# Filters of 4 heads and then of 12, head 0's rows split ahead of its strip, and the routing table made in heads 9 to 15

**Trace summary.** The page is one execution under the profiler, slowest core; times in us unless marked ns, Lnnn a source line. Parts: engine busy times, 40 slices in busy tenths (PEclk is TensorE's granted clock), DMA queues, the critical chain, the costliest instruction groups (busy, mean ns, idle before and its releaser), DMA issues.

```text
span 1276.1 us, 22957 instructions
## 1 busy us (share of the span) xinstructions
PE 1193.6 (94%) x6284; PEld 1049.3 (82%) x6285; DVE 806.5 (63%) x676; ACT 282.5 (22%) x288; POOL 198.6 (16%) x103
## 2 busy tenths in 40 slices
PE   0899799998999996999999999999998999999996
PEld 0789799998999995888888888888887887888884
DVE  7686377864676554987636766543639829918930
ACT  2343233222232221111111111111111111111110
POOL 2400000000000001221222222222221222221320
PEclk9999899999999997999999999999999999999998
DMA  6366767688987774987757777664747847756431
GB/s 169 116 217 221 230 211 250 227 263 251 265 266 234 231 237 135 260 219 193 197 132 189 196 186 188 158 167 110 181 130 195 208 121 184 197 135 166 117 75 44
DMA packets 154809, 238.36 MB, mean 187 GB/s; under 512 B 14098, under 2 KB 112530, under 8 KB 154770
## 3 DMA queue, kind: packets, MB, share of 16 engines
q1 hardware_dynamic: 90866, 134.60, 40.4%
q10 hardware_dynamic: 63904, 103.31, 27.1%
HBM read 170.46 MB, written 70.03 MB: 188 GB/s over the span
## 4 chain that ended last, share of the span: by engine, by line
PE 82%; DMA 7%; DVE 5%; issue 3%; POOL 1%; ACT 1%; SPq 0%; DVEq 0%; ACTq 0%; POOLq 0%
PE prod_ps L1075 56%; PE prod_ps L993 22%; PE turned_ps L966 4%; DMA x_dram<-x_in 3%; DMA x_in<-in_x_dram 3%; DVE wt L825 1%; DVE wt L821 1%; DVE turned L816 1%; POOL big L369 0%; ACT t_split L428 0%; POOL big L368 0%; POOL big L367 0%; DVE x_in L796 0%; PE turned_ps L959 0%; DVE raw L814 0%
## 5 line engine op out<-in xcount | busy, mean ns | idle before, releaser
L1075 PE MATMUL prod_ps<-wt,u_split 128*128 x3312 | 754.7, 390 | 18.0 <-ACT u_split L487 11.7
L1075 PEld LDWEIGHTS prod_ps<-wt,u_split 128*128 128x128 f32 x3312 | 624.0, 188 | 148.4 <-issue 18.9
L993 PE MATMUL prod_ps<-t_split,u_split 128*128 128x400 f32 (+7 forms) x2304 | 378.6, 321 | 0.6 <-DVE u_split L788 0.4
L993 PEld LDWEIGHTS prod_ps<-t_split,u_split 128*128 128x128 f32 x2304 | 365.0, 191 | 10.8 <-issue 0.8
L375 POOL TENSOR_TENSOR u_split<-plain,u_split 128x1024 fp32r<-128x1024 f32 x69 | 176.6, 2559 | 1010.8 <-ACT u_split L487 1010.8
L883 DVE STREAM_TRANSPOSE plain<-xn 128x1024 f32<-128x1024 f32 x69 | 84.9, 1231 | 190.8 <-POOL u_split L375 184.5
L494 ACT COPY res<-prod_ps 128x1024 f32<-128x1024 f32 x69 | 70.0, 1015 | 605.6 <-PE prod_ps L1075 605.6
L825 DVE TENSOR_TENSOR wt<-turned,wt 128x2048 f32 (+1 forms) x64 | 167.3, 2613 | 9.0 <-DVE wt L821 9.0
L796 DVE COPY_PREDICATED x_in<-reach,prod_ps 128x912 f32<-128x912 int32 x64 | 78.8, 1231 | 138.3 <-PE prod_ps L993 137.7
L816 DVE STREAM_TRANSPOSE turned<-raw 128x2048 f32<-128x2048 f32 x64 | 148.0, 2312 | 2.2
L428 ACT CAST t_split<-strip 128x1024 fp32r<-128x1024 f32 x64 | 67.1, 1048 | 292.1 <-PE prod_ps L993 275.6
(11 more groups left out here) (157 smaller groups left out, 111.2 us busy)
## 6 DMA issues: line engine op xcount, KB each, us to landing
raw<-in_L_cond_weight_dram SPq DMA_DIRECT2D x256, 256.0 KB, 5.3
xn<-x_dram ACTq DMA_DIRECT2D x138, 256.0 KB, 3.6
out_dram<-res ACTq DMA_DIRECT2D x138, 256.0 KB
x_in<-in_x_dram SPq DMA_DIRECT2D x64, 512.0 KB, 4.4
strip<-kpad_dram SPq DMA_DIRECT2D x64, 512.0 KB, 5.0
x_dram<-x_in ACTq DMA_DIRECT2D x64, 512.0 KB, 4.8
kpad_dram<-kmat SPq DMA_DIRECT2D x4, 64.0 KB, 2.6
c_sb<-in_L_cond_C_dram SPq DMA_DIRECT2D x1, 32.0 KB, 2.1
```

The source lines that it names most:

```text
L993: ins = T.matmul(acc[:, lo:hi], u[:, lhs, m, :], t[:, rhs, lo - P * m:hi - P * m], start=(m == 0 and (lhs, rhs) == (0, 0)), stop=last, ski ...
L1075: ins = T.matmul(prod_ps[:, s, HALF * half:HALF * half + HALF], u_split[s][:, lhs, c, :], wt[:, bass.ds(at_buf + at_w, HALF)], start=(c == ...
```

**Old kernel.**

- time, median of 3 (range): 1279.5 us (1276.26 to 1284.0)
- the profiled execution's own time: 1277.81 us
- its span: 1276.1 us
- TensorE, VectorE, ScalarE, GpSimd busy: 94%, 63%, 22%, 16%
- convolutions, second stage (TensorE busy, L993 and L1075): 378.6 us, 754.7 us
- TensorE's waits for rows of x (L966), 7 times: 16.2 us, the longest 7.1 us
- TensorE busy, 20 to 40 us and 40 to 60 us: 7.07 us, 17.27 us of 20 us each
- TensorE's granted clock, 60 to 80 us and 140 to 160 us: 0.91, 0.83

**Computes.**

```python
# x: (128, 64, 1024); length, adapter: (128,); weight: (16, 1024, 1024)
dtA = A * exp(log_dt)[:, None]                  # A = -exp(log_A_real) + 1j * A_imag, 64 heads x 64 states
Ct = C * (exp(dtA) - 1) / A
K = 2 * einsum('hn,hnl->hl', Ct, exp(dtA[:, :, None] * arange(1024))).real   # one filter of 1024 taps per head
y = causal_convolution(x, K) + x * D[:, None]   # per head, by FFT in the reference
x = x + y * (arange(1024) < length[:, None])[:, None, :]
x = x + einsum('bsi,boi->bso', x, weight[adapter])   # each batch row with the matrix of its adapter
```

**Change tried.** The filters are made in five groups: heads 0 to 3, heads 4 to 15, and three of 16 as before. Both early groups are made ahead of the first convolution, and the second is stored after the strips of heads 0 and 1 have been asked for. Head 0's rows are turned as soon as the constants are there, and split ahead of the factors (ScalarE) and within them (VectorE). The work on the routing table is cut into six steps that VectorE does behind heads 9 to 14, and its products on TensorE stand ahead of the convolutions of heads 12 and 14, in the idle buffer of turned rows.

```diff
-GROUPS = 4
-GH = H // GROUPS
+BOUNDS = (0, 4, 16, 32, 48, 64)
+GROUPS = len(BOUNDS) - 1
+GH = 16
...
-        FIRST, OTHERS = slice(0, GH), slice(GH, H)
+        PARTS = (slice(0, BOUNDS[1]), slice(BOUNDS[1], BOUNDS[2]), slice(BOUNDS[2], H))
+        LAST = len(PARTS) - 1
...
-        FILTERS_AT = {9: 1, 10: 2, 11: 3}
+        FILTERS_AT = {9: 2, 10: 3, 11: 4}
+        STARTS_AT, TILES_AT = 12, 14
...
@@ SyncE
                 sp.wait_ge(k_stored[0], 16)
-                for s in range(UNROLL):
+                for s in range(BUFS):
                     load_strip(s, s)
+                store_filters(1)
+                for s in range(BUFS, UNROLL):
+                    load_strip(s, s)
+
+                sp.wait_ge(k_stored[1], 16)
...
@@ GpSimd
-            for hs in (FIRST, OTHERS):
-                if hs == OTHERS:
+            for part, hs in enumerate(PARTS):
+                if part == LAST:
                     pool.wait_ge(u_low, 1 + FREE)
...
@@ ScalarE
-            decay(FIRST, 2)
-            for i, g in enumerate(PHASE):
-                sine(FIRST, g, 3 + i)
-            copy_filters(0)
+            rows_high(0, 0)
+            for part in range(LAST):
+                decay(PARTS[part], 2 * part + 2)
+                for i, g in enumerate(PHASE):
+                    sine(PARTS[part], g, 3 + 3 * part + i)
+                copy_filters(part)
...
@@ VectorE
+            own_phases(0)
             dve.wait_ge(long_counted, 1)
...
             for step in STEPS_OF_FACTORS:
                 step(0)
+            own_phases(1)
+            sine_phase(1)
+            add_skip(0)
+            cosine_phase(1)
+            second_phase(1)
+            rows_low(0, 0)
+            for step in STEPS_OF_FACTORS[3:]:
+                step(1)
...
+            dve.wait_ge(routed, 1)
+            go(V.tensor_copy(col[13], cols_ps[0:NA, 0:1]))
+            V.tensor_copy(route[:, :], route_ps[:, :]).then_inc(route_taken, 1)
+            dve.wait_ge(route_taken, 1)
+            add_skip(1)
...
+                for h, step in ((STARTS_AT - 3, count_tiles), (STARTS_AT - 2, add_up_slots), (STARTS_AT - 1, pick_slots),
+                                (STARTS_AT, take_starts), (TILES_AT - 1, place_pieces), (TILES_AT, take_tiles)):
+                    meanwhile[h].append(step)
...
@@ TensorE
             pe.wait_ge(consts_ready, 1)
...
+            turn_head(0, 0, 0, 0)
...
+            def find_starts(free_ps, h):
+                pe.wait_ge(u_low, h + 1 + FREE)
                 pe.wait_ge(tiles_counted, 1)
                 pe.wait_ge(picked_ready, 1)
-                T.matmul(cols_ps[0:NA, 1:2], before[0:NA, 0:NA], cols[0:NA, 0:1], start=True, stop=True
-                         ).then_inc(starts_made, 1)
-
+                T.matmul(free_ps[0:NA, 0:1], before[0:NA, 0:NA], cols[0:NA, 0:1], start=True, stop=True)
                 for i, v in enumerate((scal[:, 2:3], ones[:, 0:1])):
-                    T.matmul(rows_ps[0:1, SLOTS * i:SLOTS * i + SLOTS], v, picked[:, :], start=True, stop=True)
+                    ins = T.matmul(free_ps[0:1, HALF + SLOTS * i:HALF + SLOTS * i + SLOTS], v, picked[:, :],
+                                   start=True, stop=True)
+                ins.then_inc(starts_made, 1)
+
+            def find_steps(free_ps, h):
+                pe.wait_ge(u_low, h + 1 + FREE)
                 pe.wait_ge(at_tile_ready, 1 + PIECES)
                 for k in range(1 + PIECES):
-                    ins = T.matmul(tiles_ps[0:1, :], ones[0:NA, 0:1], at_tile[0:NA, TILES * k:TILES * k + TILES],
+                    ins = T.matmul(free_ps[0:1, 0:TILES], ones[0:NA, 0:1], at_tile[0:NA, TILES * k:TILES * k + TILES],
                                    start=(k == 0), stop=(k == PIECES))
                 ins.then_inc(rows_made, 1)
-                pe.wait_ge(table_ready, 1)
+            def filter_stage(width):
+                for i in range(LAST):
+                    pe.wait_ge(e1_ready, i + 1)
+                    make_filters(i)
+                pe.wait_ge(k_copied, LAST)
+                pe.wait_ge(route_taken, 1)
...
+                    if h - BUFS + 1 == STARTS_AT:
+                        pe.wait_ge(starts_taken, 1)
+                    if h - BUFS + 1 == TILES_AT:
+                        pe.wait_ge(tiles_taken, 1)
                     turn_head(h // UNROLL, (h + 1) % UNROLL, h + 1, (h + 1) // UNROLL)
...
+                    if h == STARTS_AT:
+                        find_starts(turned_ps[:, h % BUFS, :], h)
+                    if h == TILES_AT:
+                        find_steps(turned_ps[:, h % BUFS, :], h)
                     convolve(h // UNROLL, h % UNROLL, width)
...
+            pe.wait_ge(table_ready, 1)
             pe.wait_ge(x1_done, H + FREE)
```

More of the change, by code:

```diff
@@ L119, in cond_resid_kernel @@
         cols = place("cols", [14], F32)
+        route = place("route", [2 * NA], F32)
         at_tile = place("at_tile", [(1 + PIECES) * TILES], F32)
@@ L143, in cond_resid_kernel @@
         route_ps = prod_ps[:, 0, HALF:HALF + 2 * NA]
-        cols_ps = prod_ps[:, 0, HALF + 2 * NA:HALF + 2 * NA + 3]
-        tiles_ps = prod_ps[:, 0, HALF + 2 * NA + 3:HALF + 2 * NA + 3 + TILES]
-        rows_ps = prod_ps[:, 1, 0:2 * SLOTS]
+        cols_ps = prod_ps[:, 0, HALF + 2 * NA:HALF + 2 * NA + 2]
         def sem(name):
@@ L173, in cond_resid_kernel @@
         tiles_counted = sem("tiles_counted")
+        route_taken = sem("route_taken")
         starts_made = sem("starts_made")
+        starts_taken = sem("starts_taken")
+        tiles_taken = sem("tiles_taken")
         at_tile_ready = sem("at_tile_ready")
@@ L210, in cond_resid_kernel, with filters_ps @@
         FREE = BUFS
-        FIRST, OTHERS = slice(0, GH), slice(GH, H)
+        PARTS = (slice(0, BOUNDS[1]), slice(BOUNDS[1], BOUNDS[2]), slice(BOUNDS[2], H))
+        LAST = len(PARTS) - 1
         PHASE = (1, 3, 4)
         SINES_AT = {4: 0, 5: 1, 6: 2}
-        FILTERS_AT = {9: 1, 10: 2, 11: 3}
-        def g_buf(g):
-            return 0 if g == 0 else [h for h, at_g in FILTERS_AT.items() if at_g == g][0] % BUFS
+        FILTERS_AT = {9: 2, 10: 3, 11: 4}
+        STARTS_AT, TILES_AT = 12, 14
+        def filters_ps(g):
+            n = RB * (BOUNDS[g + 1] - BOUNDS[g])
+            if g < 2:
+                return prod_ps[0:RA, 1, HALF * g:HALF * g + n]
+            return turned_ps[0:RA, [h for h, at_g in FILTERS_AT.items() if at_g == g][0] % BUFS, 0:n]
         block = ctx.enter_context(nc.Block())
@@ L274, in store_filters @@
                     sp.wait_ge(k_ready, g + 1)
-                    sp.dma_start(kpad[GH * g:GH * g + GH, 0:L].rearrange("h (a b) -> a h b", b=RB),
-                                 kmat[0:RA, GH * g:GH * g + GH, :]).then_inc(k_stored[g], 16)
+                    sp.dma_start(kpad[BOUNDS[g]:BOUNDS[g + 1], 0:L].rearrange("h (a b) -> a h b", b=RB),
+                                 kmat[0:RA, BOUNDS[g]:BOUNDS[g + 1], :]).then_inc(k_stored[g], 16)
                 store_filters(0)
@@ L287, in _ @@
                 load_heads(first_its - 1, 0, 3)
-                for g in range(1, GROUPS):
+                for g in range(2, GROUPS):
                     store_filters(g)
@@ L413, in copy_filters, with rows_high @@
                 act.wait_ge(k_made, g + 1)
-                nc.scalar.mul(km[:, HALF * g:HALF * g + HALF], turned_ps[0:RA, g_buf(g), 0:HALF], 2.0
-                              ).then_inc(k_copied, 1)
-            decay(FIRST, 2)
-            for i, g in enumerate(PHASE):
-                sine(FIRST, g, 3 + i)
-            copy_filters(0)
+                nc.scalar.mul(km[:, RB * BOUNDS[g]:RB * BOUNDS[g + 1]], filters_ps(g), 2.0).then_inc(k_copied, 1)
+            def rows_high(s, h):
+                act.wait_ge(u_turned, h + 1)
+                nc.scalar.copy(u_split[s % BUFS][:, 0, :, :].rearrange("p c b -> p (c b)"),
+                               turned_ps[:, s % BUFS, :]).then_inc(u_high, 1)
+            rows_high(0, 0)
[4 more added lines that the diff above has]
+                copy_filters(part)
             def high_parts(it, s):
@@ L428, in high_parts @@
                 nc.scalar.copy(t_split[s % BUFS][:, 0, :], strip[s % BUFS][:, ::-1]).then_inc(t_high, 1)
-                act.wait_ge(u_turned, h + 1)
-                nc.scalar.copy(u_split[s % BUFS][:, 0, :, :].rearrange("p c b -> p (c b)"),
-                               turned_ps[:, s % BUFS, :]).then_inc(u_high, 1)
+                if not isinstance(it, int) or it or s:
+                    rows_high(s, h)
             def store_x1(it, s):
@@ L448, in _ @@
                     if h == 2:
-                        decay(OTHERS, 4)
+                        decay(PARTS[LAST], 2 * LAST + 2)
                     if h in SINES_AT:
-                        sine(OTHERS, PHASE[SINES_AT[h]], 6 + SINES_AT[h])
+                        sine(PARTS[LAST], PHASE[SINES_AT[h]], 3 + 3 * LAST + SINES_AT[h])
                     if h - 1 in FILTERS_AT:
@@ L645, in _ @@
```

(151 more changed lines are left out.)

20 lines of the change are left out of this document (2 added, 18 removed).

**Predicted.** TensorE was taken to bound nearly the whole span, leaving gains before the first convolution and in early heads' gaps: 5.2 + 3.3 - 2.2 = 6.3 us, giving 1273 us, 8 times in 10 between 1266 and 1279.5.

**After the run.** Change in run time: +0.66%.

The change made the kernel slower: 1284.3 us, median of 20 runs, against 1276.2 us of the kernel before in as many runs beside it. The ratio is 1.0066, with a 95% interval of 1.0049 to 1.0084, so by the ratio some 8.4 us were lost where 6.3 us were to be gained. The profiled execution took 1287.6 us (span 1285.9 us), above its median, while the one of before lay within 2 us of its own; the two spans therefore differ by 9.8 us.

The account below looks back on a forecast made before the run.

Parts of the forecast that it names:

- The first four heads' factors: Before the first convolution: factors of 4 heads end near 26.5 us, first filters can be stored near 29 us.
- The twelve heads' factors: On VectorE before the first convolution: some 12 operations of about 0.55 us, second factors near 36 us, copied near 38.5 us.
- slowed by GpSimd's 48 heads: VectorE's operations for the 12 heads are slowed by GpSimd's 48 heads, which now start near 32 us.
- The first convolution: Start of TensorE's convolutions: near 41 us instead of 46.2 us, 5.2 us earlier.
- the other terms of that chain: Before the first convolution: after the copy near 38.5 us, ScalarE splits strip 0, TensorE turns head 1; strip landed, table delays nobody.
- Head 4's wait for its rows: At head 4's turn: 2.17 us wait and slow next convolution (7.38 against 5.82 us); of 3.7 us, 3.3 back.
- The table's products: Between convolutions on TensorE: 1.49 us for the last five, about as much for three others; some 2.2 us at full clock.
- VectorE's small operations: In heads 9 to 15: they fit VectorE's slack; no cost was entered in the sum.
- the sum: Whole kernel: 5.2 + 3.3 - 2.2 = 6.3 us gained.
- The strongest way to the slower side: VectorE's waits for table products delay low parts or strips; TensorE stalls, clock falls: about 1286 us; slower overall 0.08.

**Why the prediction was wrong.**

The main cause of the slowdown: VectorE's factor operations for heads 4 to 15 were blocked by GpSimd. Four of them took 12.3 us in all where they take 2.2 us with GpSimd held back, and the first convolution started at 50.56 us and not near 41 us. With GpSimd's work for the other 48 heads released only after the low part of head 0's filter strip, and the rest of the change kept, the first convolution started at 41.06 us and the kernel took 0.9986 of the time before (0.9960 to 1.0013) where the change took 1.0066 (1.0049 to 1.0084). That one wait, moved, is worth about 10 us, more than the whole loss, and 9.1 us of it are seen at the start of head 16. Moving the table's last five products ahead of a wait, with GpSimd left as in the change, also brought the time down, by some 7 us to a ratio of 1.0009 (0.9982 to 1.0036). The two ratios overlap and do not say which cause is larger; the traces do, as that second move had gained only 1.9 us at head 16.

The steps of the prediction, one by one:

- The first four heads' factors were to end near 26.5 us and their filters to be stored near 29 us. They ended at 27.35 us, and the store was issued at 29.52 us. This held within 0.9 us.
- The twelve heads' factors were to follow "slowed by GpSimd's 48 heads" and be done near 36 us. This is the step that failed: the overlap was seen and priced as a mild slowdown, and it is a full wait. They were done at 46.18 us. The trace of before had the sign of it, shown below: at 22.26 us a VectorE product of 512 columns that began after GpSimd's took 1.53 us, about the length of GpSimd's own operation (1.54 us), where the product just ahead of GpSimd's took 0.69 us. Scaled to GpSimd's operations on 48 heads (2.8 to 3.8 us in that trace), each of these VectorE operations could be priced at about 3 us (an estimate). In the trace after they took 3.0 to 3.2 us.
- The first convolution was to start near 41 us, 5.2 us earlier. It started 4.4 us later. With GpSimd held back until the low part of head 0's strip it started at 41.06 us, so the other terms of that chain were right.
- Head 4's wait for its rows was to go, and 3.3 us with it. The wait went, and 4.0 us came back by head 5 in this pair of traces. In a second execution of the same early code of before that wait was 0.38 us, so the gain is at times smaller.
- The table's products were to cost 2.2 us at full clock. They cost 2.8 us, 0.97 us for the first three and 1.87 us for the last five, which ran just after a wait of 7 us and took 1.49 us there. Ahead of that wait the same five took 0.85 us.
- VectorE's small operations were to fit its slack in heads 9 to 15. They did: outside the products, the turns from head 9 to head 15 keep their distance to those of before within 0.04 us.

Timeline of the kernel before, 21 to 50 us, GpSimd's operations and the two products beside them:

```profile
21.65 0.69 DVE L700 TENSOR_TENSOR big<-pars,steps_b 128x512 f32<-128x512 f32 x1
21.70 1.54 POOL L368 TENSOR_TENSOR big<-pars,steps_a 128x512 f32<-128x512 f32 x1 [13.54 <-DVE pars L647]
...
22.26 1.53 DVE L701 TENSOR_TENSOR big<-pars,steps_a 128x512 f32<-128x512 f32 x1
...
46.02 2.77 POOL L366 TENSOR_TENSOR big<-pars,steps_a 128x1536 f32<-128x1536 f32 x1 [21.33 <-DVE u_split L788]
...
48.75 3.76 POOL L367 TENSOR_TENSOR big<-pars,steps_b 128x1536 f32<-128x1536 f32 x1
```

By the sum the kernel was to be 6.3 us ahead; at head 16 it was 3.9 us behind, and 3.9 = 4.4 - 4.0 + 0.7 + 2.8, where the 0.7 us are VectorE running late for the convolutions of heads 4 and 5. The strongest way to the slower side, stalls behind VectorE and a lower clock in heads 9 to 15, was put at about 1286 us. That number is near the measured 1284.3 us by luck: heads 9 to 15 kept pace apart from the products themselves, and the largest loss arose ahead of the first convolution. The time before from which the forecast was reckoned (1279.5 us, three runs) also lay 3.3 us above the median of 20 runs.

The Trainium skill, "SBUF — State Buffer", section "Who interferes with whom", says that a VectorE instruction with two SBUF inputs contends with a GpSimd instruction that reads SBUF, that the ports the two share are an exclusive lock, and that issue order decides which of them blocks. The traces agree: with both inputs in SBUF and GpSimd first, 3.0 to 3.2 us for 0.56 us; with VectorE first (21.65 us above), VectorE keeps its 0.69 us. An operation with one input in PSUM took 1.23 us beside GpSimd as without it.

What stays open: about half of the 8.4 us. From head 16 to the end all these kernels run the same code, and one execution of each took 1110.0 to 1119.6 us there; the change's own profile is the longest, 5.9 us above that of before. In it 1.8 us fell between the turns of heads 34 and 63, where TensorE now and then waits for rows, and 4.1 us behind the turn of head 63, most of it the second stage, where TensorE's granted clock was 0.93 between 950 and 1000 us, around a wait for a matrix, and 1.00 in the profile of before. Moving the last five products ahead of the wait gave 7 us where its trace explains 2.2 us, which would fit a later effect of theirs; but the same products added to the kernel before cost 1.5 us (a ratio of 1.0012), and the interval (0.9984 to 1.0040) just reaches the 5 to 8 us that this would ask. The 4.1 us behind head 63 do not follow the products: the two kernels that left the products where the change has them and held GpSimd back, until head 0's strip or until the 12 heads' factors, took 797.4 us and 801.6 us there, where the kernel before took 797.5 us and the change 801.7 us. Whether that part belongs to the change or is scatter is not settled.

**What to carry to other kernels.**

When a change lets GpSimd start earlier, list VectorE's operations in the new overlap, and price each that reads both operands from SBUF at the length of the GpSimd operation that it meets, not at its own. One SBUF operand is not always safe: in the kernel after, a TENSOR_SCALAR from SBUF to SBUF took 0.86 us beside GpSimd and 0.23 us without it.

```profile
22.70 0.82 POOL L381 TENSOR_TENSOR big<-pars,steps_a 128x384 f32<-128x384 f32 x1
22.75 0.86 DVE L681 TENSOR_SCALAR big<-big 128x128 f32<-128x128 f32 x1
...
24.64 0.23 DVE L681 TENSOR_SCALAR big<-big 128x128 f32<-128x128 f32 x1
```

Work that is off the critical path is best released behind the last such operation on it; here one wait, moved, turned a loss of 0.7% into no loss. Put small products of TensorE ahead of a wait that it has anyway and not behind it: the last five of the table took 0.85 us ahead of the wait for head 15's rows, and 1.49 us behind it, where the granted clock was 0.50 (155 to 160 us in the kernel after).

**What the runs showed that had not been expected.**

- The profile counts the time in which a VectorE operation is blocked as its own busy time: no idle time and no wait appears, only rows of 3.0 to 3.2 us for a size that takes 0.56 us. In the list of waits the loss shows as TensorE waiting 17.24 us for VectorE.
- Blocked operations pass one between every two of GpSimd's: four VectorE operations were held for four GpSimd operations, and GpSimd's own rows grew only from 2.77 us to 3.08 us.
- Behind TensorE's wait of 6 to 7 us for head 15's rows, the convolution varied from execution to execution: with five small products ahead of it 7.18, 7.37, 7.51 and 8.27 us, with the same five ahead of the wait 6.88 and 7.30 us, and 7.19 us in the kernel before, without them. So it is not shown that these products delay the clock's return. What all traces show is the distance between the turns of heads 15 and 16: 10.35 to 11.44 us with the products behind the wait, 8.35 to 8.78 us without them there.
